# A selective scan with a feed-forward block: TensorE's projections placed matmul by matmul, and scaled rows placed apart from the decays

### What does this kernel compute?

```python
# b = 4 sequences, L = 512, DI = 512 channels, DM = 256, 16 states, 16 dt ranks
xc    = causal_conv4(in_proj_w @ ctx)              # per channel, 4 taps
u     = silu(xc + conv_b)
x_dbl = x_proj_w @ u                               # dt_lo (16), B (16), C (16)
delta = softplus(dt_proj_w @ dt_lo + dt_proj_b)
state = state * exp(delta * A) + delta * u * B     # for each of 16 states, along L
y     = sum over states(state * C) + D * u
x1    = x + transpose(y * silu(layernorm(x)^T))
out   = x1 + layernorm(x1) @ sum(factors) / sqrt(8) + ffn_bias
```

### What was edited?

Each matmul of the conv, the x projection, the FFN and the mean of the FFN weights now has a place of its own in TensorE's table; before, they stood in groups (two chunks of a conv, two halves of an x projection, two halves of an FFN tile). The scaled rows (`row`) have places of their own in ScalarE's table, for all sequences. All places and PSUM banks are new. Of the tables the cut shows the first one or two sequences.

```diff
 PE_AT = [
-    dict(conv0=(-17, -15, -13, -11), conv=(-16, -14, -12, -10), xproj0=(-9,), xproj=(-8,), dt=(-7, -6, -5, -3),
-         brow=(-4,), bt=(-2,), dut=(-1, 0.5, 1.51, 1.52), zt=(21, 25.5, 28, 28.01), x1t=(65, 79.5, 87.5, 95.51),
-         wmean=(80,), ffn0=(99, 100, 101, 102), ffn=(99.01, 100.01, 101.01, 102.01)),
-    dict(conv=(-62.5, -54.5, -51, -47.5), xproj0=(-34.5,), xproj=(-32.5,), dt=(-25.5, -23.5, -19.5, -11.5),
-         bt=(-25.49,), dut=(-15.5, -14.5, -9, -4), zt=(16.5, 24, 26, 26.01), x1t=(78, 79, 84.5, 97.5),
-         ffn0=(99.5, 100.5, 100.52, 106.5), ffn=(99.51, 100.51, 100.53, 106.51)),
...
+    dict(conv=(-26, -25, -24, -23, -22, -21, -20, -19), xproj=(-18, -17, -14, -13), dt=(-12, -10, -9, -8), bt=(-11,),
+         brow=(-6,), dut=(-4, -3, -2, -1), zt=(30.5, 32.5, 34.5, 34.51), x1t=(66.01, 66.5, 67.5, 68.5),
+         wmean=(70, 70.01, 70.02, 70.03),
+         ffn=(75.5, 82.5, 82.51, 88.5, 97, 97.01, 97.02, 100.5, 106.5, 106.51, 106.52, 106.53, 107.5, 107.51, 107.52, 107.53)),
+    dict(conv=(-80, -79, -71, -69, -53, -52.99, -40.5, -40.49), xproj=(-22.5, -22.49, -22.48, -13.5),
+         dt=(-12, -11.99, -8.5, -7.5), bt=(-6.5,), dut=(-6.49, -6, -5.99, -4.5), zt=(43.54, 44, 46, 46.01),
+         x1t=(65.5, 68, 71.5, 73),
+         ffn=(79, 79.5, 79.51, 82, 84, 94.5, 94.51, 99.5, 101.5, 113.5, 113.51, 113.52, 117, 117.01, 117.02, 117.03)),
...
 ACT_AT = [
-    dict(far=(-16, -13, -11), conv=(-15, -14, -12, -9), usilu=(-10, -8, -7, -6), xproj=(-5,), dt=(-4, -3, -2, 1),
-         bt=(-1,), dut=(0, 1.01, 3.01, 3.02), zrstd=(14,), zsilu=(31, 31.01, 31.03, 31.05), x1t=(72, 85, 93, 100),
-         rstd=(78.02,)),
...
+    dict(far=(-16, -14, -12), conv=(-15, -13, -10, -9), usilu=(-11, -8, -6, -5), zrstd=(-7,), xproj=(-4,), bt=(-3,),
+         dt=(-2, -1, 0, 0.01), dut=(0.02, 0.04, 0.06, 1),
+         row=(None, 2, 10, 10.01, 10.02, 12, 17, 20, 25, 30, 37, 46, 52, 52.01, 52.02, 52.04),
+         zsilu=(38, 38.01, 38.03, 38.05), x1t=(66, 67, 67.02, 69), rstd=(78,)),
...
 DVE_AT = [
-    dict(tap=(-19, -18, -17, -16, -15, -14, -13, -12, -11), dt=(-10, -9, -8, -3), soft=(-7, -4, -2, 0),
-         bu=(-6, -5, -1, 1), zstat=(2, 3, 5, 5.01), gate=(64, 65, 65.02, 68.01), x1=(64.01, 65.01, 68, 69.01),
-         stats=(70, 70.01, 70.03, 70.05), wmean=(80.01, 80.02, 80.03, 80.04), ffn=(99, 100, 101, 102.01)),
...
+    dict(tap=(-27, -26, -24, -22, -20, -18, -17, -16, -15), zstat=(-25, -23, -21, -19), dt=(-14, -13, -11, -9),
+         soft=(-12, -10, -7, -5), bu=(-8, -6, -4, -3), gate=(64, 64.02, 65, 66), x1=(64.01, 64.03, 65.01, 66.01),
+         stats=(67, 70, 70.01, 70.02), wmean=(70.03, 70.04, 70.05, 70.06), ffn=(95, 100, 106.01, 107)),
+    dict(tap=(-66, -65, -55, -54.99, -44, -43, -42.99, -37, -36, -35.99, -35, -34), zstat=(-23, -22.99, -14, -13.99),
...
 POOL_AT = [
-    dict(tap=(-11, -10, -9), du=(-8, -6, -4, -3), direct=(-7, -5, -2, -1), factor=(None, 2, 14, 25, 38, 49, 60, 70),
-         znorm=(9, 9.01, 12, 17), bias=(95, 95.01, 95.02, 95.03)),
-    dict(du=(-22, -18, -14, -9), znorm=(13, 13.01, 14, 15), bias=(96, 96.01, 96.02, 97)),
...
+    dict(tap=(-16, -15, -14), znorm=(-13, -12, -10, -9), factor=(None, -11, 1, 13, 26, 38, 50, 58),
+         du=(-8, -7, -6, -5), direct=(-4, -3, -2, -1), bias=(67, 70, 70.01, 70.02)),
+    dict(du=(-11, -10, -9, -8), znorm=(40, 40.01, 40.02, 40.03), bias=(77, 77.01, 77.02, 77.03)),
...
 
     early = [(0, 0), (1, 0), (0, 1), (1, 1), (2, 0), (2, 1), (0, 2), (1, 2), (2, 2), (3, 0), (3, 1), (3, 2)]
+    early += [(t, EA) for t in range(TT)]
...
+        parts_of = dict(conv=KT, xproj=ET, ffn=ET, wmean=ET)
...
-                    i = BANKS[b][kind][j]
-                    bank_of[s] = spare[i]
-                    bank_free[s] = held[i] and emptied(*held[i])
-                    held[i] = s
-
-        def held_row(j):
-
-            if j < 2:
+                    bank = BANKS[b][kind][i]
+                    bank_of[s] = spare[bank]
+                    bank_free[s] = held[bank] and emptied(*held[bank])
+                    held[bank] = s
+
+        def row_tiles(b, n):
+
+            j = n - KEEP if b == END else -1
+            if j in (0, 1):
                 return (delta, du_t)[j][:, NB % 2]
-            return bx_t[:, (NS * END + KEEP + j - HOLD - 1) % SBX]
+            return bx_t[:, (NS * b + n - (HOLD + 1 if j > 1 else 0)) % SBX]
 
...
-            def scale(b, n):
-
-                r = NS * b + n
-                if n == (0 if b else 1):
-                    act.wait_ge(dut_ready, ET * (b + 1))
-                    act.wait_ge(bt_ready, b + 1)
-                if r > SBX:
-                    act.wait_ge(dbu_ready, row_end(r - SBX))
-                for t in range(TT):
-                    nc.scalar.activation(bx_t[:, r % SBX, t], du_t[:, b % 2, t], ACT.Copy,
-                                         scale=bt[:, b % 2, t, DR + n:DR + n + 1]).then_inc(bx_ready, 1)
-
             def unit(k):
                 b, n, e = unit_of(k)
-                if e == 0 and k and k < UA:
-                    scale(b, n)
...
-                elif kind == "hold":
-                    r = NS * END + KEEP + j
-                    if j == 0:
+                elif kind == "row":
+                    r = NS * b + j
+                    if j == (0 if b else 1):
+                        act.wait_ge(dut_ready, ET * (b + 1))
+                        act.wait_ge(bt_ready, b + 1)
+                    if r == NS * END + KEEP:
                         act.wait_ge(decay_ready, UB * END)
                         act.wait_ge(du_ready, ET * END)
-                        act.wait_ge(dut_ready, ET * NB)
-                        act.wait_ge(bt_ready, NB)
-                    elif j == 1:
+                    elif r == NS * END + KEEP + 1:
                         act.wait_ge(bx_ready, TT * (NS * END - 1))
-                    else:
+                    elif r > NS * END + KEEP:
                         act.wait_ge(dbu_ready, row_end(r - HOLD - 1))
+                    elif r > SBX:
+                        act.wait_ge(dbu_ready, row_end(r - SBX))
                     for t in range(TT):
-                        nc.scalar.activation(held_row(j)[:, t], du_t[:, b % 2, t], ACT.Copy,
-                                             scale=bt[:, b % 2, t, DR + KEEP + j:DR + KEEP + j + 1]).then_inc(
-                                                 bx_held, 1)
+                        nc.scalar.activation(row_tiles(b, j)[:, t], du_t[:, b % 2, t], ACT.Copy,
+                                             scale=bt[:, b % 2, t, DR + j:DR + j + 1]).then_inc(bx_ready, 1)
...
             def stage(kind, b, j):
-                k = ET * b + j
-                bank = bank_of[kind, b, j]
-                if bank_free.get((kind, b, j)):
-                    pe.wait_ge(*bank_free[kind, b, j])
-                if kind in ("conv0", "conv"):
-                    chunks = range(KT)
+                i, c = divmod(j, parts_of.get(kind, 1))
+                if kind == "ffn" and b == END:
+                    i, c = early[j]
+                k = ET * b + i
+                bank = bank_of[kind, b, i]
+                if c == 0 and bank_free.get((kind, b, i)):
+                    pe.wait_ge(*bank_free[kind, b, i])
+                if kind == "conv":
                     if b == 0:
-                        c = 0 if kind == "conv0" else 1
-                        if j == 0:
-                            pe.wait_ge(in_in[c], 16)
-                            pe.wait_ge(ctx_first[c], 16)
-                        chunks = chunks[c:c + 1]
+                        pe.wait_ge(in_in[c], 16)
+                        pe.wait_ge(ctx_first[c], 16)
                     elif j == 0:
                         pe.wait_ge(ctx_in, 16 * b)
-                    for c in chunks:
-                        last = nc.tensor.matmul(bank[:], w_in[:, c, j * P:(j + 1) * P], ctx_t[:, c], start=(c == 0),
-                                                stop=(c == KT - 1))
-                    if kind == "conv":
+                    last = nc.tensor.matmul(bank[:], w_in[:, c, i * P:(i + 1) * P], ctx_t[:, c], start=(c == 0),
+                                            stop=(c == KT - 1))
+                    if c == KT - 1:
                         last.then_inc(projected, 1)
-                elif kind in ("xproj0", "xproj"):
-                    if b == 0:
+                elif kind == "xproj":
+                    if j == 0:
                         pe.wait_ge(xp_in, 16)
-                    split = 2 if b else EA
-                    for e in range(split) if kind == "xproj0" else range(split, ET):
-                        pe.wait_ge(u_ready, ET * b + e + 1)
-                        last = nc.tensor.matmul(bank[0:R, :], w_xp[:, e], u[:, e], start=(e == 0),
-                                                stop=(e == ET - 1))
-                    if kind == "xproj":
+                    pe.wait_ge(u_ready, ET * b + c + 1)
```

(149 more changed lines are left out.)

5 lines of the change are left out of this document (removed).

### What did one profiled run look like?

How to read it: one execution, slowest core, us unless ns; L and a number is a source line. 1 busy time by engine, 2 the same in 40 slices (tenths; PEclk the granted TensorE clock), 3 DMA queues, 4 the chain that set the end, 5 groups by cost and what they waited for, 6 DMA issues and landing times. The chain is left out here.

```text
span 504.0 us, 7607 instructions
## 1 busy us (share of the span) xinstructions
PE 434.0 (86%) x2640; PEld 312.1 (62%) x2640; DVE 410.4 (81%) x467; ACT 404.3 (80%) x659; POOL 412.5 (82%) x323
## 2 busy tenths in 40 slices
PE   8869869878787989999969776999988768999997
PEld 3238656656574666567748556646776757667763
DVE  2689987888999995669998986557999978569985
ACT  4779978999996879938996877697899978989400
POOL 0299999998985898859975898485999799959973
PEclk9968999999999999999997999899999989999999
DMA  8385064377065000028120000000542000010002
GB/s 288 128 336 85 1 125 68 101 169 167 4 166 83 2 0 2 21 74 318 50 85 1 2 1 1 0 28 35 170 188 86 1 0 1 21 43 22 2 1 83
DMA packets 13495, 37.30 MB, mean 74 GB/s; under 512 B 1601, under 2 KB 1729, under 8 KB 11409
## 3 DMA queue, kind: packets, MB, share of 16 engines
q1 hardware_dynamic: 9184, 28.84, 15.2%
q0 software_dynamic: 3696, 7.34, 9.0%
q10 hardware_dynamic: 576, 0.64, 0.4%
HBM read 32.49 MB, written 4.33 MB: 73 GB/s over the span
## 5 line engine op out<-in xcount | busy, mean ns | idle before, releaser
L410 POOL TENSOR_TENSOR prod<-state,c_row 128x512 f32<-128x512 f32 x256 | 326.9, 1378 | 58.1 <-DVE state L605 38.9
L605 DVE TENSOR_TENSOR_SCAN state<-decay,dbu 128x512 f32<-128x512 f32 x252 | 293.6, 1205 | 43.6 <-PE dbu L718 16.9
L489 ACT ACTIVATE decay<-delta,a_neg 128x512 f32<-128x512 f32 x256 | 170.2, 713 | 33.1 <-DVE state L605 32.7
L718 PE MATMUL dbu<-ident,bx_t 128*128 128x128 f32 x976 | 155.7, 283 | 39.7 <-ACT bx_t L478 19.2
L739 PE MATMUL acc<-ident,prod 128*128 128x128 f32 x1024 | 158.6, 278 | 14.6 <-POOL prod L410 11.8
L718 PEld LDWEIGHTS dbu<-ident,bx_t 128*128 128x128 f32 x976 | 111.2, 143 | 78.7 <-DVE state L605 36.2
L478 ACT ACTIVATE bx_t<-du_t,bt 128x512 f32<-128x512 f32 x236 | 150.5, 710 | 0.1
L739 PEld LDWEIGHTS acc<-ident,prod 128*128 128x128 f32 x1024 | 120.1, 143 | 30.2 <-POOL prod L410 24.8
L818 PE MATMUL spare<-w_ffn,h_t 128*128 128x512 f32 x96 | 43.4, 599 | 0.6 <-DVE delta L640 0.3
L431 POOL TENSOR_SCALAR zs<-xin,zmv,zrs 128x512 f32<-128x512 f32 x16 | 34.5, 2182 | 1.1 <-ACT zrs L535 1.0
L678 DVE SCALAR_TENSOR_TENSOR xin<-spare,xrs,xin 128x512 f32<-128x512 f32 x13 | 9.8, 750 | 25.2 <-PE spare L818 22.2
(11 more groups left out here) (92 smaller groups left out, 341.2 us busy)
## 6 DMA issues: line engine op xcount, KB each, us to landing
c_row<-c_scratch SPq DMA_DIRECT2D x16, 1024.0 KB, 5.5
w_ffn<-factors POOLq DMA_DIRECT2D x7, 1024.0 KB, 9.3
xin<-x SPq DMA_DIRECT2D x4, 1024.0 KB, 6.6
out<-xin SPq DMA_DIRECT2D x16, 256.0 KB, 2.0
ctx_t<-ctxT SPq DMA_DIRECT2D x3, 512.0 KB, 3.7
w_ffn<-factors SPq DMA_DIRECT2D x1, 1024.0 KB, 10.0
ctx_t<-ctxT ACTq DMA_DIRECT2D x2, 256.0 KB, 4.0
w_in<-winT SPq DMA_DIRECT2D x2, 256.0 KB, 3.8
```

The lines of the kernel that those rows point to most:

```text
L410: nc.gpsimd.tensor_tensor(prod[:, k % SPR], state[:, k % SST], c_row[:, n], ALU.mult).then_inc(multiplied, 1)
L489: nc.scalar.activation(decay[:, k % SDA], delta[:, b % 2, e], ACT.Exp, scale=a_neg[:, e, n:n + 1]).then_inc(decay_ready, 1)
L605: nc.vector.tensor_tensor_scan(state[:, k % SST], decay[:, k % SDA], bu[:, k] if k < ET else dbu[k % SDBU][:], 0.0, ALU.mult, ALU.add).the ...
L718: last = nc.tensor.transpose(dbu[k % SDBU][:, t * P:(t + 1) * P], row[:, t, e * P:(e + 1) * P], ident[:])
```

### What were the times without the change?

| | before |
|---|---|
| median of 3 runs | 504.07 us |
| profiled execution, its own time | 505.77 us |
| span of the profiled execution | 504.0 us |
| TensorE matmul busy | 434.0 us (86%) |
| VectorE busy | 410.4 us (81%) |
| ScalarE busy | 404.3 us (80%) |
| GpSimd busy | 412.5 us (82%) |

### What happened to the run time?

Run time went down by 6.4%.

The changed kernel takes 473.35 us (median of 4 runs, 473.27 to 473.55) against 504.89 us before (4 runs); the ratio is 0.936 with a 95% interval of 0.930 to 0.942.

The account below looks back on a forecast made before the run. The prediction saw no single engine bounding the whole loop; where the change acts, TensorE's order of work does. It summed 504 - 9 (dense stretches) - 2 (first sequence) = 493 us, range 483 to 505 us.

Parts of the forecast that it names:

- I take a quarter of it as recovered, 9 us: Dense FFN stretches in three sequences: VectorE idles about 11.8 us in one, 35 us at stake; a quarter, 9 us, won.
- The second term: First sequence: normalisations leave the loop for the opening, 9 us out; first scans some 4 us later; 2 us gained.
- The rival: Row bursts delay decays, late delta costs VectorE some 4 us at three sequence changes, dense stretches return: 511 us; slower, chance 0.15.

### Why the prediction had the direction and not the size

The forecast was 493 us in a range of 483 to 505 us; the kernel takes 473.35 us, and 504.89 us before.

**Main cause.** Each sequence's FFN, 16 matmuls in one piece, made a slab of eight units in which TensorE was busy for 22.1 to 22.2 of 22.2 to 22.4 us and VectorE for only 11.9 to 13.7 us. The change spreads these matmuls and moves the rest of the work along with them, so that TensorE's gaps elsewhere take them up: over the four sequences TensorE's idle time fell from 65.9 to 34.7 us and VectorE's from 80.5 to 42.8 us, and that fall of 37.7 us, less 5.5 us more idle time in the opening, is the gain (32.2 us in the traces). Put together again with every other new place kept, the FFN made the kernel 518.3 us, though there the first FFN also met the third sequence's conv. But spreading the FFN isn't enough: with the scaled rows tied to their states again, the eight units of each slab still take 36.6 us in all, as in the changed kernel, where they took 67.0 before, and the kernel takes 513.3 us. The same holds from the first scan of the last sequence to the end:

| unit 192 to the end | FFN in one piece | FFN spread |
|---|---|---|
| other places as before | 123.05 us | 123.78 us |
| other places new | 123.10 us | 112.82 us |

The upper right figure is from a run that spread only this FFN in the kernel before (507.6 us), with its transposes and bias additions moved ahead of it; the lower left one is from the run of 518.3 us. Neither part gives anything there alone, at the places tried; together they give 10.2 us. The windows suggest why: over the 24 units around that slab, TensorE was busy for 39.08 and ScalarE for 39.07 of 40.37 us. With the FFN alone spread ScalarE set the time (37.49 of 37.52 us busy); with the FFN alone in one piece TensorE did (21.89 of 22.09 us in the slab, ScalarE 11.03). With both changed the 24 units take 30.31 us and all engines are nearly full (28.0 to 30.3 us). The 24 units use 24 scaled tiles and 24 decays; ScalarE made 36 and 27 in them before, 27 and 22 after, so less of its work stands there.

**The step that failed: "I take a quarter of it as recovered, 9 us".** The forecast took VectorE's idle time in one dense stretch, 11.8 us, for each of three sequences, which put 35 us at stake; it counted a quarter, on the ground that spread matmuls still have to run between scans. In the eight units of each slab VectorE idled for 8.6, 9.0 and 10.5 us, 28.0 us in all, and 2.2 us are left there; over the sequences its idle time fell by 37.7 us, four times the 9. The argument missed that TensorE had room between scans: of its 65.9 us of gaps in the sequences, 31.2 are gone. It also gave the new places of the scaled rows no gain and only a risk, where the gain is lost without them (513.3 us). A quarter was a guess with no row behind it. A bound from rows would have been the engines' busy time in each sequence: 87 to 105 us for each of VectorE, ScalarE and GpSimd, and 90 to 107 us for TensorE, against 108 to 125 us taken.

**The second term was off in its steps and small in its sum.** The first sequence's normalisations were to leave the loop, the first scan to start some 4 us later, the first scan from PSUM (40.15 us) to move little, and 2 us to be won. The first scan started 11.2 us later, the first one from PSUM at 47.62 us, and at unit 64 the kernel was 2.3 us behind. Part of it is a detail of the order that the diff shows: the root stands between two SiLU of u in ScalarE's table, and the timeline of the changed opening has what that costs.

```profile
16.73 1.28 ACT L533 ACT_TABLE_LOAD   x1
18.02 0.30 ACT L533 ACTIVATE zln<-zmv,eps 128x4 f32<-128x4 f32 x1
18.34 1.28 ACT L535 ACT_TABLE_LOAD   x1
19.63 0.21 ACT L535 ACTIVATE zrs<-zln 128x4 f32<-128x4 f32 x1
19.86 1.28 ACT L526 ACT_TABLE_LOAD   x1
```

Three table loads, 3.84 us, come ahead of the last two u; the copy of x_dbl starts at 23.88 us, where it started at 19.41. (The Trainium skill, "ScalarE activation tables: per-element evaluation and per-set limits", "What a function is on this engine", puts two functions of different sets one load of 1283 ns apart; the trace's 1.28 us agrees.) Still the move pays in the new order: with the normalisations back in the loop the kernel took 487.06 us, 13.7 us more, part of it a wait of 4.15 us by GpSimd for the root, where the kernel before has 1.0 us of such waits in all. Moved alone in the kernel before, they cost 7 us (511.9 us).

**The rival came about in part.** It had bursts of scaled rows hold up the decays, a late delta make VectorE wait at each change of sequence, and dense stretches return elsewhere. VectorE's waits for decays fell from 13.5 to 7.7 us. The first eight units of the second and third sequence got shorter (21.5 to 19.9 and 22.3 to 17.8 us), those of the last longer (15.7 to 20.4 us). And dense stretches did return: units 104 to 120, behind the first slab, take 35.1 us where they took 21.6, and units 176 to 184 take 16.0 us where they took 9.5. The first half of units 104 to 120 in the changed kernel:

```profile
204.85:222.95 18.10, 17.77 (x100) 11.80 (x99) 13.39 (x16) 14.51 (x25) 17.63 (x12) 1.00 0.29 102
```

TensorE is full there again, with FFN matmuls of the first sequence among its work, and units 64 to 128 win only 3.7 us in all. The new places of the rows, which the rival feared, were no loss: tied to their states again, the rows made the kernel 513.3 us.

**What stays open.** The undoings add up to far more than the gain (45 us for the FFN in one piece, 40 us for the rows tied to their states, 15 us for matmuls in groups, 13.7 us for the normalisations in the loop), since each leaves places that were worked out for the whole order; so the gain can't be split among the parts. Which of the other new places make the room for the FFN isn't settled. The rows aren't shown to: with them tied, units 216 to 240 around the last slab took 31.95 us (30.30 in the changed kernel), and 6.9 of the 7.0 us lost from unit 192 on stand in the first eight units.

### What carries over to other kernels?

When four engines are each busy for most of a stretch, look for slabs in which one is full and the rest are not, and for gaps of that engine elsewhere. Moving work off the first engine can win at most down to the busy time of the second fullest engine in the stretch, unless that one is relieved in the same step: with the FFN alone spread, 24 units went from 40.37 to 37.52 us, with ScalarE busy for 37.49 of them, and the units beside lost as much. Engines that take their instructions in order passed blocks of several microseconds on to the others here (GpSimd's became 5.49 us for TensorE and 6.04 us for VectorE), so judge a re-ordering whole; one part of it alone can cost time. An activation of another table set between two of one set cost three table loads in the opening; in the kernel before, the same root behind a load that had been made anyway cost none. That it would cost none behind the last SiLU of the opening is likely, but no run tried it.
